# Reordering the first attention slots of a modulated attention and mixture-of-experts block, and a buffer of its own for the last output tile

### Which function is being tuned?

```python
mod = (silu(c) @ wmod).reshape(8, 6, 1, 256)
sa, ca, ga, sb, cb, gb = mod[:, 0], ..., mod[:, 5]
ga = (2 * (ga >= 0) - 1) * maximum(abs(ga), 0.25)      # gb the same
h = layernorm(x) * (1 + ca) + sa
# attention: 16 query heads, 4 key heads, D = 128
q, k = rope(h @ wq), rope(h @ wk); v = h @ wv
q = q / (norm(q) + eps) * query_scale                  # k the same
scores = tanh(q @ k.T * scale / 50) * 50, window |i - j| <= 128
x = x + ga * ((softmax(scores) @ v) @ wo)
h = layernorm(x) * (1 + cb) + sb
# 8 experts, F = 256, the first two with low-rank terms; w from a router
mid = silu(h @ Wg) * (h @ Wu)
x = x + gb * sum_e w[e] * (mid @ Wd[e])
```

### What was edited?

- The dummy matmuls at the start go from 18 to 14.
- The first slot's two projections (both halves of the second query group) follow the first scores directly; the modulation rows (eight matmuls of 128x256 that give ga and gb) come behind them, ahead of slot 1. ScalarE's order for slot 0 is written out: tanh, squares of the first projection, exp, squares of the second, one split, the copy of the modulation rows.
- GpSimd masks the first probabilities after it has made the first query rows of slot 0, not before.
- Loading x for sequences 1 to 7 is cut into two transfers: sequence 1, and the rest.
- The four steps that turn modulation rows into gates move from the ends of slots 2, 4, 5, 6 to those of slots 4, 6, 7, 8; two weight splits move from slots 0 and 1 to slots 1 and 2 (ScalarE's share of the first stays in slot 0).
- In the last tile the parts get a buffer of their own instead of one shared with the tiles before it, so that VectorE doesn't wait for GpSimd's additions out of the shared one; and the first two of its four additions are made by GpSimd.

```diff
-SLOT_SPLIT = {0: [5], 1: [6], 3: [7], 5: [8], 7: [9]}
+SLOT_SPLIT = {1: [5], 2: [6], 3: [7], 5: [8], 7: [9]}
-GATE_STEPS = (2, 4, 5, 6)
+GATE_STEPS = (4, 6, 7, 8)
...
+        part_last = place("part_last", [P, 4, E], F32, k_at[1] + 4 * 4 * E + 4 * 2 * TT * E)
...
-            sp.dma_start(x_all[:, TT:NT, :], a["x"][:, TT:NT, :]).then_inc(x_in[1], 16)
+            sp.dma_start(x_all[:, TT:2 * TT, :], a["x"][:, TT:2 * TT, :]).then_inc(x_in[1], 16)
+            sp.dma_start(x_all[:, 2 * TT:NT, :], a["x"][:, 2 * TT:NT, :]).then_inc(x_in[2], 16)
...
-                sp.wait_ge(last_add, at_t + 1)
+                sp.wait_ge(first_add, at_t + 1) if at_t < 2 else sp.wait_ge(last_add, at_t - 1)
...
TensorE:
-                if live(s) and s:
+                if live(s):
                     scores(s)
...
-            keep_busy(18)
+            keep_busy(14)
...
             scores(0)
+            for bb, p in units_of(0):
+                project(bb, p)
             for j, block_of in enumerate((2, 5)):
...
-            for s in range(LAST + 1):
+            for s in range(1, LAST + 1):
                 slot(s)
...
ScalarE:
                 for c in SLOT_SPLIT.get(s, ()):
-                    split_w(c)
+                    if s > 1:
+                        split_w(c)
...
             split_w(4)
-            for s in range(LAST + 1):
+            soft(0)
+            square(0, HEAD + 2)
+            expo(0)
+            square(0, HEAD + 3)
+            split_w(5)
+            act.wait_ge(mod_rows, 1)
+            act.activation(grow, ps_y[0:B, :], ACT.Copy).then_inc(gate_rows, 1)
+            for s in range(1, LAST + 1):
                 slot(s)
-                if s == 0:
-                    act.wait_ge(mod_rows, 1)
-                    act.activation(grow, ps_y[0:B, :], ACT.Copy).then_inc(gate_rows, 1)
...
VectorE:
-                if e == NE - 1 and 2 * n + half >= 2:
+                if e == NE - 1 and 2 <= 2 * n + half < 2 * LATE:
                     dve.wait_ge(final_add, 2 * n + half - 1)
...
-                        dve.scalar_tensor_tensor(part[:, half, t, :], src, w, gates_b[:, 2 * n + half, :], ALU.mult, ALU.mult).then_inc(acc_done, 1)
-                        if n == LATE:
+                        dst = part_last[:, at_t, :] if n == LATE else part[:, half, t, :]
+                        dve.scalar_tensor_tensor(dst, src, w, gates_b[:, 2 * n + half, :], ALU.mult, ALU.mult).then_inc(acc_done, 1)
+                        if n == LATE and half == 1:
                             dve.wait_ge(acc_done, 2 * d + t + 1)
-                            dve.tensor_tensor(acc[n][:, at_t, :], acc[n][:, at_t, :], part[:, half, t, :], ALU.add).then_inc(last_add, 1)
+                            dve.tensor_tensor(acc[n][:, at_t, :], acc[n][:, at_t, :], dst, ALU.add).then_inc(last_add, 1)
...
GpSimd:
-                if live(s):
+                if live(s) and s:
                     apply_mask(s)
...
                 for bb, p in units[:1]:
                     norm_of(bb, p)
                     unit_rows(bb, p)
+                if s == 0:
+                    apply_mask(0)
                 for bb, p in units[1:]:
                     norm_of(bb, p)
...
+            for at_t in range(2):
+                pool.wait_ge(acc_done, 2 * (2 * len(TILES) - 2) + at_t + 1)
+                pool.tensor_tensor(acc[LATE][:, at_t, :], acc[LATE][:, at_t, :], part_last[:, at_t, :], ALU.add).then_inc(first_add, 1)
```

More of the change, by code:

```diff
@@ L89 @@
 SLOT_EXPERT = {57: [(0, 0)], 58: [(0, 1)], 60: [(0, 2)], 62: [(1, 0), (1, 1)], 63: [(1, 2)]}
+FIRST_LOW = (57, 58)
 ROUTE_FROM = {g: 16 * g + 24 for g in range(LATE)}
@@ L366, in build @@
         ps_last = [ps_turn[:, 1, 0:E], ps_y[:, 0:E], ps_o[:, 0:E], ps_s[:, 0, 0:E]]
-        x_in = [sem("x_first"), sem("x_rest")]
+        x_in = [sem("x_first"), sem("x_second"), sem("x_rest")]
         raw_in = [sem(f"raw_in{n}") for n in range(len(LOADS))]
@@ L465, in build @@
         last_add = sem("last_add")
+        first_add = sem("first_add")
         block = ctx.enter_context(nc.Block())
@@ L1145, in norm_stats @@
             def norm_stats(b):
-                dve.wait_ge(x_in[0] if b == 0 else x_in[1], 16)
+                dve.wait_ge(x_in[min(b, 2)], 16)
                 if b:
@@ L1485, in slot @@
                     h_tail(b + 1)
-                for e, m3 in SLOT_EXPERT.get(s, ()):
-                    if (e, m3) in ((0, 0), (0, 1)):
-                        split_first(m3)
+                if s in FIRST_LOW:
+                    split_first(FIRST_LOW.index(s))
                 if i == 2 and 1 <= b <= B:
```

### What did one profiled run look like?

The page is one execution under the profiler, slowest core; times in us unless marked ns, Lnnn a source line. Parts: engine busy times, 40 slices in busy tenths (PEclk is TensorE's granted clock), DMA queues, the critical chain, the costliest instruction groups (busy, mean ns, idle before and its releaser), DMA issues.

```text
span 811.2 us, 14350 instructions
## 1 busy us (share of the span) xinstructions
PE 799.1 (99%) x5124; PEld 712.6 (88%) x5124; DVE 549.6 (68%) x1146; ACT 424.3 (52%) x765; POOL 391.7 (48%) x541
## 2 busy tenths in 40 slices
PE   9889999999999999999999999999999999999997
PEld 8678899999999999999998998899888888888886
DVE  5668787476577679568669868667785454454575
ACT  4866666566566656656656665643353232332322
POOL 2677686576567567567557656220010010110492
PEclk9999999999999999999999999999999999999999
DMA  8200010000000000000000000203110110100002
GB/s 334 100 27 2 23 38 1 1 8 2 1 7 2 1 2 6 2 1 7 1 2 8 1 2 1 78 1 68 63 40 1 40 40 1 40 0 1 2 1 104
DMA packets 8021, 21.50 MB, mean 27 GB/s; under 512 B 1544, under 2 KB 4232, under 8 KB 7824
## 3 DMA queue, kind: packets, MB, share of 16 engines
q1 hardware_dynamic: 7376, 20.51, 7.5%
q10 hardware_dynamic: 576, 0.08, 0.1%
HBM read 18.48 MB, written 2.11 MB: 25 GB/s over the span
## 4 chain that ended last, share of the span: by engine, by line
PE 86%; POOL 4%; issue 2%; DVE 2%; ACT 1%; POOLq 0%; DVEq 0%; ACTq 0%
PE ps_o L659 14%; PE ps_proj L536 8%; PE ps_proj L538 8%; PE ps_proj L537 8%; PE ps_s L536 6%; PE ps_s L537 6%; PE ps_s L538 6%; PE ps_turn L588 4%; PE ps_y L536 4%; PE ps_y L537 4%; PE ps_y L538 4%; PE ps_turn L606 3%; PE ps_turn L536 2%; PE ps_turn L537 2%; PE ps_turn L538 2%
## 5 line engine op out<-in xcount | busy, mean ns | idle before, releaser
L659 PE MATMUL ps_o<-vaug,probs 128*128 128x129 f32 x1024 | 135.9, 276 | 1.6 <-DVE o_rows L1268 1.0
L659 PEld LDWEIGHTS ps_o<-vaug,probs 128*128 128x128 f32 x1024 | 129.5, 192 | 8.4 <-issue 3.1
L983 ACT ACTIVATE ps_s<-ps_s,knorm 128x512 f32<-128x512 f32 x128 | 79.1, 656 | 104.2 <-PE ps_s L538 104.1
L1660 POOL TENSOR_TENSOR we_lo<-raw_e,we_hi 128x512 fp32r<-128x512 f32 x22 | 28.4, 1315 | 182.3 <-ACT we_hi L1026 182.3
L1605 POOL TENSOR_TENSOR root<-ssq,powers 128x4 f32<-128x4 f32 x76 | 77.7, 1022 | 68.4 <-DVE ssq L1229 66.4
L1264 DVE RECIPROCAL rden<-ps_o 128x2 f32<-128x2 f32 x128 | 21.6, 169 | 125.0 <-PE ps_o L659 124.6
L1234 DVE TENSOR_TENSOR prod<-ps_proj,cs 128x1024 f32<-128x1024 f32 x76 | 92.4, 1215 | 3.9 <-ACT sq L922 3.9
L536 PE MATMUL ps_proj<-w_hi,h_hi 128*128 128x512 f32 x192 | 83.2, 433 | 0.4 <-DVE h_lo L1178 0.4
L1621 POOL TENSOR_TENSOR prod<-prod 128x512 f32<-128x512 f32 x62 | 80.0, 1291 | 0.6 <-DVE prod L1234 0.6
L536 PE MATMUL ps_y<-wo_hi,oT_hi 128*128 128x256 f32 x256 | 75.8, 296 | 0.0
L538 PE MATMUL ps_proj<-w_hi,h_lo 128*128 128x512 f32 x192 | 75.7, 394 | 0.0
(11 more groups left out here) (211 smaller groups left out, 2194.3 us busy)
## 6 DMA issues: line engine op xcount, KB each, us to landing
raw_e<-in_we SPq DMA_DIRECT2D x8, 768.0 KB, 4.4
raw_p<-in_wqkv SPq DMA_DIRECT2D x6, 512.0 KB, 8.5
raw_e<-in_wo SPq DMA_DIRECT2D x4, 512.0 KB, 11.9
x_all<-in_x SPq DMA_DIRECT2D x1, 1792.0 KB, 7.8
out<-acc SPq DMA_DIRECT2D x3, 512.0 KB, 2.6
x_all<-in_wmod SPq DMA_DIRECT2D x1, 1024.0 KB, 10.4
gates_a<-gate_rows_dram SPq DMA_DIRECT2D x8, 128.0 KB, 2.9
gates_b<-gate_rows_dram SPq DMA_DIRECT2D x1, 1024.0 KB, 8.1
```

Source lines behind the costliest of these rows:

```text
L659: mm = pe.matmul(ps_o[:, h * (D + 1):(h + 1) * (D + 1)], probs[:, s % 2, at:at + P], vaug[b % 2][:, k, i // 2, :], start=(h == 0 and k == ...
L983: act.activation(ps_s[:, t, :], ps_s[:, t, :], ACT.Tanh, scale=knorm[:, b % 2, t, i // 2:i // 2 + 1]).then_inc(tanh_done, 1)
```

### What were the times without the change?

| | value |
|---|---|
| median of 3 executions | 812.0 us |
| the profiled execution's own time | 812.97 us |
| its span in the profile | 811.2 us |
| TensorE busy | 799.1 us (99%) |
| VectorE busy | 549.6 us (68%) |
| ScalarE busy | 424.3 us (52%) |
| GpSimd busy | 391.7 us (48%) |
| chain of work that ended last | TensorE 86%, GpSimd 4%, issue 2%, VectorE 2%, ScalarE 1% |

### What happened to the run time?

New time over old: 0.9965, so close to no change.

The changed kernel took 809.4 us (median of 7 executions, 809.27 to 811.24) against 812.46 us for the kernel before (7 executions): a ratio of 0.9965, 95% interval 0.9954 to 0.9977. That is 0.35% faster; the medians differ by 3.06 us. The forecast was 807.8 us.

What follows compares the result with a forecast made beforehand. TensorE was taken to bound the kernel, busy 799.1 of 811.2 us. Chain with head 2.4, clock 1.1 and tail 0.7 summed to 4.2 us, so 807.8 us, 8 in 10 between 805.4 and 810.8.

Steps and rivals of the forecast that it cites:

- The bound: Whole kernel: TensorE bounds it, busy 799.1 of 811.2 us; gains only in its idle time, dummy matmuls and low clock.
- Four dummy matmuls fewer: Head of the kernel: worth at most 1.6 us at the mean duration, taken as 1.0 us.
- The chain to the third slot's scores: First slots, from the squares through GpSimd's query rows: 2.2 + 1.0 from the head - 0.8 for masks = 2.4 us.
- Putting the projections ahead of the modulation rows: Slot 0: squares come about 2.2 us sooner, against two masks of 0.41 us each now inside the chain.
- the weight split, which had been called free: First slots: the moved weight splits were taken as free, like the gate steps and the cut transfer of x.
- The wait for the mask is covered by the later one: TensorE's new wait before its first product with the values takes only time the later wait would have taken anyway.
- The clock: Behind the idle stretch, granted clock 0.57 for 4 us cost 1.7 us; most expected back, 1.1 us counted.
- The tail: Kernel's end: VectorE's chain loses a 0.69 us wait and two additions; stores keep part; 0.7 us counted.

### Why was the forecast near, and which of its steps were wrong?

The kernel went from 812.46 to 809.4 us, a gain of 3.06 us where 4.2 was forecast. The main cause is that TensorE's idle time ahead of the third slot's scores is shorter: 3.84 us in the two waits right ahead of them before, 2.15 in one after. With every wait between the first and the third slot's scores counted, a new one of 0.93 us for the first mask too, it is 4.45 us before and 3.07 after. That pays twice. The scores start sooner, and in about half of the executions, to judge by their mean clocks, TensorE's clock no longer falls behind the wait. Between the starts of certain scores the traces show, in us (the first slot is slot 0, the third slot 2):

| kernel | slot 0 to 2 | slot 2 to 3 | slot 3 to 4 | slot 4 to 5 |
|---|---|---|---|---|
| before | 16.77 | 8.50 | 8.69 | 9.68 |
| changed | 15.21 | 8.45 | 9.16 | 8.68 |
| changed, old order in slot 0 | 15.77 | 9.78 | 8.83 | 9.67 |
| the same, idle time filled with dummy matmuls | 15.79 | 6.93 | 9.47 | 9.67 |
| changed, weight splits in their old slots | 16.19 | 8.55 | 8.68 | 9.68 |
| changed, first mask ahead of the sum and scaling | 14.45 | 6.93 | 9.45 | 9.63 |
| changed, idle time filled with dummy matmuls | 15.21 | 6.97 | 9.40 | 9.68 |
| changed, tail put back (same head) | 15.23 | 8.56 | 8.85 | 9.67 |

That the sum came so near is partly luck: several of the steps below missed, and their errors offset each other in part. The steps one by one:

- The bound was rightly placed. TensorE is busy for 798.1 of 808.0 us after the change, and what was won in the profiled execution lies in the first 68 us and behind the last matmul.
- Four dummy matmuls fewer: forecast 1.0 us, measured 0.84 at the first scores. That is one pair of profiles: in the seven with 14 dummies these took 5.10 to 6.26 us, and the first scores started at 25.65 to 27.29 us, so the size is uncertain. In four profiles of variants with 14 dummies TensorE then waited 0.3 to 0.8 us for the load of the identity matrix, so fewer than 14 would have gained little there.
- The chain to the third slot's scores, with the head's part in it: forecast 2.4 us, measured 2.40 (43.72 to 41.32). The sum was right for partly wrong reasons. Putting the projections ahead of the modulation rows was counted at 2.2 us less 0.8 for the masks, 1.4 in all; with the old order put back and all else kept, the distance from the first to the third slot's scores grew by only 0.56 us. The other 1.0 us came from the weight split, which had been called free. In the kernel before, GpSimd's scaling of the query rows took 2.03 us, beside VectorE's split:

```profile
35.83 1.22 DVE L1174 TENSOR_TENSOR wo_lo<-raw_e,wo_hi 128x1024 fp32r<-128x1024 f32 x1
...
35.91 2.03 POOL L1628 TENSOR_TENSOR rows<-prod,rnorm 128x512 f32<-128x512 f32 x1
```

After the change, with the split one slot later, it took 1.04. With the splits back in their slots the distance grew by 0.98.
- "The wait for the mask is covered by the later one" was wrong. The first product with the values waited 0.93 us for it, and behind it stand the third group's projection, its squares and its rotary product, which VectorE makes ahead of the low halves that the scores need. With the mask moved ahead of GpSimd's sum and scaling, GpSimd's last row was ready at the same distance from the first scores, 12.3 us, and the third slot's scores came 0.76 us sooner. That is where the new order lost most: measured from the first scores, GpSimd's last row came 2.30 us sooner than before (12.28 against 14.58), the third slot's scores only 1.56.
- The clock: forecast 1.1 us, on the ground that most of the low stretch would come back. This step missed in the profiled execution and was right in kind for the timed ones. In the profile the clock was 0.64 from 40 to 44 us and the stretch was as dear as before (8.45 against 8.50 us). But of 32 timed executions of the kernel before that were run beside the variants, none had a mean clock above 0.998, while 4 of the changed kernel's 7 had 0.999 or 1.0, and 8 of 17 with those of the variant whose tail alone was put back. A mean clock says only that the clock fell somewhere: the profile of the filled old order has 0.997 with the full clock at these slots, as its clock fell to 0.50 in the head, and the profile before has 0.996 with 0.50 also from 809 to 811 us, where TensorE had no work left. A mean of 0.999 or more leaves no room for the fall. At the full clock the stretch takes 6.97 us, so each such execution should gain 1.5 there. That the clock carries most of what the new order is worth was tried directly. With the old order the kernel took 811.82 us; with that same order and 14 dummy matmuls in its two idle stretches it took 809.45, about the changed kernel's 809.4, and seven of nine executions had a mean clock of 0.999 or 1.0 where none of ten had it without the dummies. Not all of that is a gain on the kernel before, though: with the old order put back the low clock cost more than it had there (9.78 us between the third and the fourth slot's scores, against 8.50). What the order itself brings, 0.56 us in the trace, the time doesn't resolve.
- Left out of the forecast: giving back. At the full clock the next slots run into work of VectorE that doesn't get faster with TensorE. Where the clock held, the stretch from the fourth slot's scores to the fifth's took 9.40 to 9.47 us, with a wait of about 0.5 us for a weight split that the change had moved one slot later; before, it took 8.69. So some 0.7 of the 1.5 us is returned at once.
- The tail: forecast 0.7 us. VectorE's chain became 1.0 us shorter, but the span ends only 0.27 us sooner behind the last matmul, and 0.25 us later with the tail put back. The four stores are issued in order by one queue, 0.33 to 0.46 us each. The second waits for GpSimd's second addition, which took 0.92 us where VectorE's take 0.42 and ended at 804.89; the last starts at 805.79 though VectorE's last addition ended at 805.18. So an addition that the change itself gave to GpSimd holds back the stores behind it; leaving the second one to VectorE was not tried. The term was over-sized by 0.4 us.

For an execution at the full clock these numbers close: 0.84 + 1.56 + 1.53 (slot 2 to 3) - 0.71 (slot 3 to 4) + 0.25 = 3.5 us, and the changed kernel's executions at the full clock have spans of 807.5 and 807.6 us against the 811.2 of the profile before, 3.6 less. So close an agreement is luck in part, as the terms come from single profiles whose heads differ by up to 1.6 us. The profiled execution, at 808.0, reached nearly the same with the low clock, because in its slot 4 one meeting of VectorE and GpSimd went the other way, which was worth 1.0 us (8.68 against 9.68 in the table).

Two pages bear on this. The Trainium skill, "SBUF — State Buffer", section "SBUF: two separate sides", says that a VectorE instruction with two SBUF inputs and a GpSimd one that reads SBUF take a shared port pair in turns, whoever starts first holding it for the whole instruction. The traces agree in the main: two that start at 60.94 us take 1.23 and 2.38 us, so the held one, GpSimd's sum, takes 1.1 us more than alone, and GpSimd's sum beside a rotary product, whose one input lies in PSUM, keeps its 1.28. The Trainium skill, "TensorE: Matmul & The Clock Gate", section "Wait — 56ns, not 53.3ns?", puts the distance of two matmuls of 512 columns at 426.7 ns at 1.2 GHz and 215.7 ns at 2.4 GHz. The changed kernel's trace has 426 ns in the low stretch (41.91 to 44.04 us, five distances) and 232 ns at the full clock (50.00 to 51.16 us), so the low stretch is the 1.2 GHz level and the full clock measures some 16 ns more here.

What stays open is why the clock falls in one execution and not in the next of the same kernel: the records of timed executions give only the mean clock, and both profiles with this head unchanged, the changed kernel's and that with the tail put back, happened to show the low clock. With the mask moved ahead, TensorE idled 2.42 us in two waits right ahead of the scores (1.01 and 1.41) and not 2.15 in one, and its four executions were two at a mean clock of 1.0 and two at 0.998, much like the changed kernel's. Nor were the moved gate steps and the cut transfer of x tried alone; all variants keep both, so what they are worth is not shown.

### What carries over to other kernels?

A wait of TensorE is worth more than its length where the clock falls behind it. Before moving work, try dummy matmuls in the idle stretch: with the old order they alone gave 1.3 us (by the ratios) to 2.4 us (by the medians). And look at every two-input split of VectorE that runs beside GpSimd on a chain, since moving one was worth 1.0 us at the next scores, more than the 0.56 us of the reordering itself; about half of it was due again one slot later, where the moved work has to be done, and the time of the whole kernel (809.66 us with the splits back, 809.4 without) doesn't resolve the rest. A store waits in its queue for the ones ahead of it: shortening the last chain by 1.0 us moved the end by about 0.3, because an earlier store waited for a slower engine.

### What did the runs show of the hardware that was not expected?

- One and the same kernel holds the full clock in some executions and loses it in others. The changed kernel's seven spans are 807.5, 807.5, 807.6 and 807.6 us at clocks of 0.999 to 1.0, and 808.0, 808.4 and 809.5 at 0.998, 0.997 and 0.995. One profile can so show a price that about half of the timed executions don't pay.
- When a split of VectorE (128x1024, two inputs in SBUF) and a sum of GpSimd start together, the loser takes 1.0 to 1.1 us longer, nearly the length of the winner's instruction: 2.36 against 1.23 us for VectorE, 2.38 against 1.28 for GpSimd, and 1.40 against 0.41 for a mask that started 0.57 us behind a split. When both start at the same hundredth of a microsecond, either can win, and 1 us hangs on it.
